# New instruction orders and PSUM tenants in a two-layer graph kernel, with ScalarE copying the aggregate

## The chip, the cores and the metric

The kernel runs on the 8 cores of one Trainium2 chip. Each core takes 8 of 64 graphs and runs the same program; no core talks to another. The metric is the device time of the slowest core in microseconds (us). Five queues of instructions run side by side on a core: TensorE (PE; PEld is its weight load), VectorE (DVE), ScalarE (ACT), GpSimd (POOL) and SyncE (SP, which here only issues DMAs). Each queue runs strictly in the order in which it is written, and they meet only at semaphores.

## What is computed

Every graph has 128 nodes with 128 features and a 128 x 128 adjacency matrix.

```python
h = relu(layernorm(x))
x = x + L0(h, adj)
h = relu(layernorm(x))
x = x + L1(h, adj)

def L0(h, adj):
    agg = epsilon * h + adj @ h
    t = silu(rmsnorm(agg @ W1 + b1))          # 128 -> 512
    return t @ W2 + b2                        # 512 -> 128

def L1(h, adj):                               # the adjacency is not used here
    c = relu(bn1(conv1(h)))                   # width 1
    xc = relu(bn2(conv2(c)) + h)              # width 17, 8 padding
    s = h @ w_se.T + b_se                     # 3 numbers a node
    A = exp(-pairwise_squared_distance(s))
    nmp = A @ relu(h @ w_msg.T + b_msg)
    return gru(concat(xc, nmp), h)            # r, z and n gates
```

## The kernel before

The 8 graphs of a core are handled as 4 pairs (index a, 0 to 3) in the first layer and as 2 groups of 4 graphs (index g) in the second. All four pairs and both groups are in flight at once; what runs when is set by five lists of calls, one for each engine's queue, at the end of each block of the kernel. Each call waits for the semaphores that it needs and raises one when done.

**First layer, for each pair.** DVE takes the layernorm's moments (`layernorm1`), POOL turns them into a scale and a shift (`layernorm1_scale`), ACT applies them (`layernorm1_relu`), PE multiplies by the adjacency (`aggregate`). The aggregate lies in PSUM and is copied to SBUF by `aggregated`, on DVE (L976 to L978). From it PE computes the four blocks of W1 (`w1`), and ahead of that the mean square of the result by way of the Gram matrix of W1: `gram_matrix` once, then `quadratic` (PE, then DVE), `mean_square` (PE), `mean_square_eps` (DVE), `inverse_rms` (POOL), `rms_rows` (PE), `inverse_rms_row` (ACT, `rms_row`). With that row DVE scales each block (`v_of`, L997), ACT takes silu (`silu_of`), PE applies W2 (`w2`), DVE adds x and b2 (`residual1`, L1003; the sum x + b2 is made by POOL in `x_plus_b2`).

**Second layer.** `layernorm2` (DVE), its scale (POOL), `layernorm2_relu` (ACT), a transpose on PE (`h2_by_features`). From here on products are made in three parts: a weight and an activation are each split into a rounded high part and a low part, and a product is high x high, low x high and high x low: a **triple** of matmuls at L333, L334 and L337. The high parts are made by ACT (`split_high`, `h2_high`, `conv1_high`), the low ones by DVE (`split_low`, L946, `h2_low`, `conv1_low`). Weights are split in lots: `layer1`, `conv2_a`, `conv2_b`, `tap_sums` (sums of neighbouring taps, made by `sum_taps`, L954) and `ih`. conv2 has 26 triples a group (`conv2_p0_tap`, `conv2_p1_tap`, `conv2_p2_tap`). Beside it run `seeds`, `distance_operands` (four ACT instructions a group), `distances`, `exponential` (whose first use loads another table into ACT), `masked` (DVE), `messages`, `message_sum`, `message_relu` and `gather`; then the gates (`r_of_h2`, `n_of_xc` and so on), two tanh, and a chain on DVE from `reset` to `output`. Results leave in three units: group 0, and the halves of group 1.

**PSUM.** There are 8 banks. Who lives in which bank is a table of constants (`FIRST_BANK` to `IN_BANK`, L59 to L72); a call that takes over a bank waits until its last tenant was read, by a wait written in PE's list ahead of the call.

**Loads.** SP issues all loads at the start, in one queue. b2 and b_msg come from two DMAs of their own that spread one row over all partitions (L320, L324). PE runs matmuls of constants (`keep_warm`) where it would have nothing to do.

Of the kernel before, what the change touches and what calls it, by code (L numbers as in the profile page):

```python
# [30 lines left out]
W_COLS = {"w1t": HC * (P + 1), "w1": HC * P, "w2": HC * P, "msg": P, "conv1": P, "se": P, "hh": 3 * P, "conv2": TAPS * P,  # L31
          "ih": 6 * P, "tap_sums": (TAPS - 1) * P // 2}
W_AT = {}
for _name in W_COLS:
# [5 lines left out]
LOADS = {"w1t": (W_AT["w1t"], W_AT["w1"]), "w1": (W_AT["w1"], W_AT["w2"]), "w2": (W_AT["w2"], W_AT["msg"]),  # L40
         "layer1": (W_AT["msg"], W_AT["conv2"]), "conv2_a": (W_AT["conv2"], CONV2_MID), "conv2_b": (CONV2_MID, W_AT["ih"]),
# [17 lines left out]
FIRST_BANK = (3, 5, 0, 1)  # L59
SECOND_BANK = (2, 4, 6, 7)  # L60
KEPT_BANK = (3, 2)
SEED_BANK = (0, 0)
MSG_BANK = (5, 0)
DIST_BANK = (0, 4)
NMP_BANK = (3, 0)
P1_BANK = (4, 7)
P0_P2_BANK = (3, 6)
R_BANK = (5, 3)
Z_BANK = (1, 5, 6)
HN_BANK = (3, 6)  # L70
IN_BANK = (4, 7)
GRAM_BANK, BIAS_BANK = 1, 0  # L72
# [6 lines left out]
def build(nc, lots, vectors, b_msg, b2, out):  # L79
    with ExitStack() as ctx:  # L80
# [3 lines left out]
        def sem(name):  # L84
            return ctx.enter_context(nc.semaphore(name))
# [5 lines left out]
        b_msg_sb = sb("b_msg_sb", [P, P])  # L91
        b2_sb = sb("b2_sb", [P, P])
# [78 lines left out]
        vec_loaded, b_msg_loaded, b2_loaded = sem("vec_loaded"), sem("b_msg_loaded"), sem("b2_loaded")  # L171
# [123 lines left out]
        def _(sp):  # L295
# [24 lines left out]
            sp.dma_start(b2_sb[:], b2.partition_broadcast(P)).then_inc(b2_loaded, 16)  # L320
# [3 lines left out]
            sp.dma_start(b_msg_sb[:], b_msg.partition_broadcast(P)).then_inc(b_msg_loaded, 16)  # L324
# [6 lines left out]
        def _(pe):  # L331
# [225 lines left out]
            keep_warm(3)  # L557
            gram_matrix()
            aggregate(0)
            keep_warm(3)  # L560
            quadratic(0)
            w1(0, 0)
            w1(0, 1)
            aggregate(1)
            keep_warm(1)
            mean_square(0)
            quadratic(1)
            w1(1, 0)
            aggregate(2)
            mean_square(1)  # L570
            rms_rows(0)
            w1(1, 1)
            quadratic(2)
            w1(0, 2)
            w1(0, 3)
            aggregate(3)
            mean_square(2)
            rms_rows(1)
            pe.wait_ge(b1_mean_sq_ready, 1)
            w1(2, 0)  # L580
            quadratic(3)
            w1(1, 2)
            w1(1, 3)
            rms_rows(2)
            pe.wait_ge(gram_ready, 1)
            w1(3, 0)
            mean_square(3)
            w1(3, 1)
            w1(2, 1)
            w2(0, 0)  # L590
            rms_rows(3)
            w2(0, 1)
            w2(1, 0)
            pe.wait_ge(x1_ready, 1)
            kept_by_features(0)
            w1(2, 2)
            w1(2, 3)
            w1(3, 2)
            w1(3, 3)
            w2(1, 1)  # L600
            keep_warm(4, conv1_ps(0))
            h2_by_features(0)
            kept_by_features(1)
            w2(2, 0)
            pe.wait_ge(x1_ready, 2)
            messages(0)
            w2(2, 1)
            conv1(0)
            h2_by_features(1)
            w2(3, 0)  # L610
            pe.wait_ge(x1_ready, 3)
            seeds(0)
            w2(3, 1)
            messages(1)
            pe.wait_ge(c1_ready, 1)
            kept_by_features(2)
            conv1(1)
            pe.wait_ge(kept_ready, 1)
            n_of_h2(0)
            h2_by_features(2)  # L620
            pe.wait_ge(x1_ready, 4)
            z_of_h2(0)
            pe.wait_ge(msg_sum_ready, 1)
            r_of_h2(0)
            seeds(1)
            pe.wait_ge(c1_ready, 2)
            conv2_p1_tap(0, 0)
# [726 lines left out]
```

## Time and profile before

| | us |
|---|---|
| median of 3 runs | 83.24 |
| lowest and highest run | 82.59 and 83.43 |
| the profiled execution | 83.16 |
| its span on the slowest core (core 4), first to last instruction | 81.4 |
| spans of the other seven cores | 80.1 to 80.6 |
| PE busy in the span (480 matmuls) | 73.4 |
| DVE, ACT and POOL busy | 52.5, 44.2 and 21.7 |

The time of an execution is the slowest core's span and some 1.8 us around it. Rows of the profile give a start, counted from the span's start, and a duration. A PE matmul's duration holds the tail of its pipeline, so that matmuls in a row overlap; how much work they are is read from the distance between starts, or from the chain, which counts them without overlap. One fp32 matmul appears as two entries (x2 for one call).

### The profile page before, as it was taken

The numbers are of one execution on the slowest core, as the hardware profiler recorded it, in microseconds if no ns is written. First come the engines' busy times: TensorE is split into PE (matmuls) and PEld (weight loads), VectorE is DVE, ScalarE is ACT, GpSimd is POOL, SyncE is SP. The second block draws the span as 40 slices with busy tenths as digits, with TensorE's granted clock in tenths as the row PEclk, the third lists the DMA queues.
The fourth block names the chain that finished last, engine by engine and source line by source line (L and its number), as shares of the span: only waits on it lengthen the run. The fifth ranks groups of instructions, "written<-read, shape, count | busy, mean of one in ns | idle before, by whom it ended". The sixth has DMA issues, their size and how long they took to land.

```text
span 81.4 us, 1548 instructions; the slowest of 8 cores (80.1 to 81.4 us)
## 1 busy us (share of the span) xinstructions
PE 73.4 (90%) x480; PEld 66.1 (81%) x480; DVE 52.5 (64%) x159; ACT 44.2 (54%) x88; POOL 21.7 (27%) x39
## 2 busy tenths in 40 slices
PE   2996998999989699999999999999999999999900
PEld 2773986988879597889899998999999998788800
DVE  4750878499999999989760238200269407968980
ACT  4312144649937749695999999900023523554510
POOL 3074749632966060412320002500000052000000
PEclk9999999999999999999999999999999999999995
DMA  0979896991000000000000000000000000000303
GB/s 9 186 112 314 253 239 41 314 378 65 8 0 0 0 0 0 4 0 0 8 0 0 0 4 0 8 0 0 0 4 0 0 8 0 0 0 0 129 0 129
DMA packets 3032, 4.50 MB, mean 55 GB/s; under 512 B 464, under 2 KB 2000, under 8 KB 3024
## 3 DMA queue, kind: packets, MB, share of 16 engines
q1 hardware_dynamic: 2880, 4.39, 20.7%
q8 instruction: 4, 0.07, 0.4%
q10 hardware_dynamic: 144, 0.01, 0.1%
q14 instruction: 4, 0.03, 0.1%
HBM read 3.88 MB, written 0.52 MB: 54 GB/s over the span
## 4 chain that ended last, share of the span: by engine, by line
PE 64%; DVE 14%; DMA 7%; issue 6%; ACT 3%; DVEq 1%; SPq 1%
PE bank L333 13%; PE bank L337 12%; PE bank L334 12%; DMA w_raw<-lots 7%; PE bank L408 5%; PE bank L399 4%; DVE w_lo L946 3%; PE bank L359 3%; PE bank L447 2%; PE bank L454 2%; PE bank L462 2%; DVE v L997 2%; PE bank L416 2%; PE bank L372 2%; PE bank L423 1%
## 5 line engine op out<-in xcount | busy, mean ns | idle before, releaser
L333 PE MATMUL bank<-c_hi,w_hi 128*128 128x248 f32 (+3 forms) x52 | 15.3, 294 | 0.0
L337 PE MATMUL bank<-c_lo,w_hi 128*128 128x248 f32 (+3 forms) x52 | 14.8, 284 | 0.0
L334 PE MATMUL bank<-c_hi,w_lo 128*128 128x248 f32 (+3 forms) x52 | 14.8, 284 | 0.0
L333 PEld LDWEIGHTS bank<-c_hi,w_hi 128*128 128x128 f32 x52 | 9.8, 189 | 0.3 <-issue 0.2
L1222 POOL TENSOR_TENSOR rstd<-var,minus_half 128x2 f32<-128x2 f32 x8 | 6.1, 764 | 14.7 <-DVE var L965 11.5
L334 PEld LDWEIGHTS bank<-c_hi,w_lo 128*128 128x128 f32 x52 | 9.8, 189 | 0.1
L337 PEld LDWEIGHTS bank<-c_lo,w_hi 128*128 128x128 f32 x52 | 9.8, 189 | 0.0
L750 ACT ACTIVATE v<-v,vec 128x256 f32<-128x256 f32 x16 | 7.4, 501 | 4.1 <-DVE v L997 4.1
L345 PE MATMUL bank<-warm_x,warm_w 128*128 128x512 f32 (+1 forms) x19 | 7.9, 558 | 1.6 <-DVE warm_w L1109 1.6
L399 PE MATMUL bank<-agg,w_raw 128*128 128x256 f32 x32 | 8.5, 382 | 0.0
L408 PE MATMUL bank<-w_raw,v 128*128 128x128 f32 x64 | 8.3, 275 | 0.0
L408 PEld LDWEIGHTS bank<-w_raw,v 128*128 128x128 f32 x64 | 7.9, 192 | 0.1
L1259 POOL TENSOR_TENSOR mix_even<-h,p 128x256 f32<-128x256 f32 x2 | 1.5, 764 | 23.3 <-ACT p L798 23.3
L1052 DVE SCALAR_TENSOR_TENSOR even_part<-bank,bn_scale,mix_even 128x256 f32<-128x256 f32 x2 | 1.0, 484 | 9.8 <-PE bank L337 7.2
L997 DVE SCALAR_TENSOR_TENSOR v<-bank,vec,rms_row 128x256 f32<-128x256 f32 x16 | 6.9, 473 | 0.0
L345 PEld LDWEIGHTS bank<-warm_x,warm_w 128*128 128x128 f32 x19 | 5.0, 292 | 2.4 <-DVE warm_w L1109 1.6
L946 DVE TENSOR_TENSOR w_lo<-w_raw,w_hi 128x544 fp32r<-128x544 f32 (+3 forms) x8 | 6.6, 839 | 0.0
L740 ACT ACTIVATE h<-x_in,shift,rstd 128x128 f32<-128x128 f32 x8 | 3.5, 485 | 5.3 <-POOL shift L1225 3.4
L399 PEld LDWEIGHTS bank<-agg,w_raw 128*128 128x128 f32 x32 | 5.7, 190 | 0.6
L794 ACT ACTIVATE kernel_a<-bank 128x512 f32<-128x512 f32 x2 | 1.2, 598 | 7.8 <-PE bank L454 7.8
L729 ACT CAST w_hi<-w_raw 128x1088 fp32r<-128x1088 f32 (+3 forms) x5 | 4.7, 954 | 0.9 <-DVE w_raw L954 0.9
L333 PE MATMUL bank<-h_hi,w_hi 128*128 128x256 f32 (+1 forms) x15 | 5.1, 341 | 0.0
(123 smaller groups left out, 170.6 us busy)
## 6 DMA issues: line engine op xcount, KB each, us to landing
w_raw<-lots SPq DMA_DIRECT2D x2, 544.0 KB, 10.4
w_raw<-lots SPq DMA_DIRECT2D x2, 384.0 KB, 9.2
x_in<-lots SPq DMA_DIRECT2D x4, 128.0 KB, 5.8
adj_in<-lots SPq DMA_DIRECT2D x4, 128.0 KB, 5.6
w_raw<-lots SPq DMA_DIRECT2D x2, 256.0 KB, 6.0
w_raw<-lots SPq DMA_DIRECT2D x1, 258.0 KB, 6.1
out<-tanh_z SPq DMA_DIRECT2D x1, 256.0 KB, 2.0
out<-tanh_z SPq DMA_DIRECT2D x2, 128.0 KB, 1.8
```

Source lines behind the costliest of these rows:

```text
L333: nc.tensor.matmul(out_ps, part(w_hi, name, block_), hi, start=first, stop=False)
L334: nc.tensor.matmul(out_ps, part(w_lo, name, block_), hi, start=False, stop=False)
L337: return nc.tensor.matmul(out_ps, part(w_hi, name, block_), lo, start=False, stop=last)
L345: nc.tensor.matmul(ps, warm_w[:], warm_x[:, 0:ps.shape[1]], start=True, stop=True)
L399: nc.tensor.matmul(hidden_ps(a, c), raw("w1", c), agg[:, a], start=True, stop=True).then_inc(w1_done[a], 1)
L408: last = nc.tensor.matmul(w2_ps(a)[:, graph(j)], v[:, a % 2, c, graph(j)], raw("w2", c), start=c == 0, stop=c == HC - 1)
L729: nc.scalar.copy(w_hi[:, split_cols(lot)], w_raw[:, SPLITS[lot]]).then_inc(hi_ready[lot], 1)
L740: nc.scalar.activation(h1[:, a % 2, j], x_in[:, a, j], ACT.Relu, bias=shift1[:, a, j:j + 1], scale=rstd1[:, a, j:j + 1]).then_inc(h1_ready, 1)
L750: nc.scalar.activation(v[:, a % 2, c], v[:, a % 2, c], ACT.Silu, scale=col(f"rms_{c}")).then_inc(silu_ready[a], 1)
L946: nc.vector.tensor_tensor(w_lo[:, at:at + n], w_raw[:, raw_at:raw_at + n], w_hi[:, at:at + n].bitcast(F32), ALU.subtract).then_inc(lo_read ...
L997: nc.vector.scalar_tensor_tensor(v[:, a % 2, c], hidden_ps(a, c), col(f"b1_{c}"), rms_row[:, a], ALU.add, ALU.mult).then_inc(v_ready[a], 1)
L1222: nc.gpsimd.tensor_tensor(rstd[:, a], var[:, a], minus_half[:], ALU.pow).then_inc(rstd_ready, 1)
```

## The change

It replaces the five lists and the table of banks, and changes three things beside them.

1. `aggregated` moves from DVE to ACT; it copies the same 128 x 256 block.
2. The order on every engine and the waits in PE's list that follow from the new banks are new. The low parts of late weights (`tap_sums`, `ih`) and part of the second layernorm's work stand later on DVE; the high part of `ih` stands later on ACT. The first pair's `aggregate` stands ahead of `gram_matrix`. `keep_warm` has 8 + 2 + 1 + 2 calls instead of 8 + 3 + 3 + 1 and 4 short ones. POOL's scale and shift of the layernorms become two calls that stand side by side.
3. b2 and b_msg become 128 columns of the weights, repeated over the partitions by the host, in the lots `w2` and `layer1`. Their two DMAs and two buffers go.

```diff
-W_COLS = {"w1t": HC * (P + 1), "w1": HC * P, "w2": HC * P, "msg": P, "conv1": P, ...
+W_COLS = {"w1t": HC * (P + 1), "w1": HC * P, "b2": P, "w2": HC * P, "b_msg": P, "msg": P, "conv1": P, ...
...
-FIRST_BANK = (3, 5, 0, 1)
-SECOND_BANK = (2, 4, 6, 7)
-KEPT_BANK = (3, 2)
...
-DIST_BANK = (0, 4)
-NMP_BANK = (3, 0)
...
-Z_BANK = (1, 5, 6)
-HN_BANK = (3, 6)
-IN_BANK = (4, 7)
+FIRST_BANK = (0, 1, 3, 1)
+SECOND_BANK = (7, 2, 6, 4)
+KEPT_BANK = (2, 7)
...
+DIST_BANK = (6, 6)
+NMP_BANK = (1, 6)
...
+Z_BANK = (0, 0, 3)
+HN_BANK = (7, 4)
+IN_BANK = (4, 1)
...
-            sp.dma_start(b2_sb[:], b2.partition_broadcast(P)).then_inc(b2_loaded, 16)
...
-            sp.dma_start(b_msg_sb[:], b_msg.partition_broadcast(P)).then_inc(b_msg_loaded, 16)
...
@@ scalar
+            def aggregated(a):
+                act.wait_ge(agg_done, a + 1)
+                nc.scalar.copy(agg[:, a], agg_ps(a)).then_inc(agg_ready, 1)
...
@@ vector
-            def aggregated(a):
-                dve.wait_ge(agg_done, a + 1)
-                nc.vector.tensor_copy(agg[:, a], agg_ps(a)).then_inc(agg_ready, 1)
...
@@ tensor, the list's end
             r_of_xc(1)
-            pe.wait_ge(p1_ready, 2)
+            pe.wait_ge(n_in_ready, 1)
+            n_of_h2(1)
+            pe.wait_ge(tanh_r_ready, 1)
             n_of_nmp(1)
-            pe.wait_ge(tanh_r_ready, 1)
+            kept_by_features(3)
+            n_of_xc(1)
+            pe.wait_ge(tanh_z_ready, 1)
             z_of_h2(1)
-            n_of_xc(1)
+            pe.wait_ge(tanh_r_ready, 2)
+            z_of_h2(2)
             z_of_nmp(1)
-            pe.wait_ge(conv_sum_ready, 2)
-            z_of_h2(2)
-            kept_by_features(3)
             z_of_nmp(2)
             z_of_xc(1)
             z_of_xc(2)
```

How the lists differ is shown at three places. Line numbers of the changed kernel are its own: its L996 is L997 of before, its L949 is L946, its L1002 is L1003, its L957 is L954.

DVE before, in the middle of the first layer: from the last aggregate copy (`agg`) over the low parts of both conv2 lots (`w_lo`, four pieces of 544 columns) and the tap sums (`w_raw`) to the first pair's residual (`x1`).

```order
L978 COPY agg<-bank7 128x256
L990 TENSOR_SCALAR mean_sq<-bank6,mean_sq_bias 128x2
L946 TENSOR_TENSOR w_lo<-w_raw,w_hi 128x544 x2
L985 SCALAR_TENSOR_TENSOR quad<-bank7,gram_bias,agg 128x256
L946 TENSOR_TENSOR w_lo<-w_raw,w_hi 128x544 x2
L990 TENSOR_SCALAR mean_sq<-bank7,mean_sq_bias 128x2
L997 SCALAR_TENSOR_TENSOR v<-bank5,vec,rms_row 128x256 x2
L997 SCALAR_TENSOR_TENSOR v<-bank4,vec,rms_row 128x256 x2
L954 TENSOR_TENSOR w_raw<-w_raw 128x1024
L1003 TENSOR_TENSOR x1<-bank3,x_b2 128x256
```

The same place in the change:

```order
L996 SCALAR_TENSOR_TENSOR v<-bank1,vec,rms_row 128x256
L984 SCALAR_TENSOR_TENSOR quad<-bank6,gram_bias,agg 128x256
L996 SCALAR_TENSOR_TENSOR v<-bank1,vec,rms_row 128x256
L996 SCALAR_TENSOR_TENSOR v<-bank2,vec,rms_row 128x256 x2
L957 TENSOR_TENSOR w_raw<-w_raw 128x1024
L984 SCALAR_TENSOR_TENSOR quad<-bank4,gram_bias,agg 128x256
L1002 TENSOR_TENSOR x1<-bank0,x_b2 128x256
```

The copy and the four pieces of `w_lo` are gone from between the second pair's `v` and the first residual; the tap sums still stand there. The pieces of conv2 now stand among the fourth pair's `v` and the first `c1_lo` (`conv1_low`), those of `tap_sums` and `ih` behind the first conv2 triples.

ACT in the first layer before: the applications of the layernorm (`h1`), the copy of the Gram matrix, the first high parts of weights (`w_hi`), the first rms rows and silus (`v`); each `h1` x2 is one pair.

```order
L740 ACTIVATE h1<-x_in,shift1,rstd1 128x128 x2
L733 COPY gram<-bank1 128x129
L740 ACTIVATE h1<-x_in,shift1,rstd1 128x128 x4
L729 CAST w_hi<-w_raw 128x640
L740 ACTIVATE h1<-x_in,shift1,rstd1 128x128 x2
L745 COPY rms_row<-bank2 128x256
L750 ACTIVATE v<-v,vec 128x256
L729 CAST w_hi<-w_raw 128x1088
```

The same place in the change, with three of the four copies of `agg`:

```order
L739 ACTIVATE h1<-x_in,shift1,rstd1 128x128 x2
L724 COPY agg<-bank7 128x256
L732 COPY gram<-bank1 128x129
L739 ACTIVATE h1<-x_in,shift1,rstd1 128x128 x2
L724 COPY agg<-bank2 128x256
L744 COPY rms_row<-bank7 128x256
L739 ACTIVATE h1<-x_in,shift1,rstd1 128x128 x2
L749 ACTIVATE v<-v,vec 128x256 x2
L724 COPY agg<-bank6 128x256
L739 ACTIVATE h1<-x_in,shift1,rstd1 128x128 x2
```

No `agg` stood on ACT, and no `w_hi` stands here any more. The third `h1` now stands behind the first rms row, the fourth behind the third copy.

ACT in the second layer before: the last distance operands (`dist_l`, `dist_r`) of group 0, conv1's results of the third pair, the table load and the first exponential (`kernel_a`).

```order
L789 ACTIVATE dist_l<-bank0,vec 32x512
L790 ACTIVATE dist_r<-bank0,vec 32x512
L773 ACTIVATE c1_hi<-bank6,bn_bias,bn_scale 128x2x2x64
L761 CAST h2_hi<-bank7 128x256
L778 ACTIVATE c1<-bank6,bn_bias,bn_scale 128x2x128
L765 COPY h2<-bank7 128x256
L794 ACT_TABLE_LOAD
L794 ACTIVATE kernel_a<-bank0 128x512
```

The table load and the first exponential in the change, with the last high part (`ih`) and the four distance operands of group 1 ahead of them:

```order
L728 CAST w_hi<-w_raw 128x768
L786 ACTIVATE dist_l<-bank1,vec 32x512
L787 ACTIVATE dist_r<-bank1,vec 32x512
L788 ACTIVATE dist_l<-bank1,vec 32x512
L789 ACTIVATE dist_r<-bank1,vec 32x512
L793 ACT_TABLE_LOAD
L793 ACTIVATE kernel_a<-bank6 128x512
```

They stood behind the operands of group 0, and now stand behind those of group 1, which need the last `seeds`.

## Rows read from the trace of the kernel before

**Rows 1.** Spans and granted clock of the slowest core and of a typical one

```profile
core 4: 81.4 us, clock 0.988
core 5: 80.4 us, clock 0.989
```

**Rows 2.** Core 4 by stretch: length, busy time (instructions) by engine, granted clock, DMA share, GB/s

```profile
16.00:24.00 8.00, 8.00 (x51) 7.01 (x51) 8.00 (x18) 5.35 (x10) 4.08 (x5) 1.00 0.33 127
24.00:32.00 8.00, 7.00 (x50) 6.15 (x49) 7.90 (x22) 5.87 (x14) 3.05 (x5) 1.00 0.00 0
39.25:72.00 32.75, 32.73 (x247) 31.19 (x245) 14.47 (x33) 18.63 (x34) 4.23 (x6) 1.00 0.01 2
```

**Rows 3.** Chain that ended last, core 4, in order of time: start, us, what

```profile
10.80 0.42 DVE agg L978
...
17.45 0.88 PE bank L399 x4
...
19.20 0.43 DVE agg L978
...
19.74 1.24 DVE w_lo L946 x2
...
21.32 1.07 DVE w_lo L946 x2
...
26.71 0.42 DVE x L1003
...
29.41 0.89 PE bank L408 x8
...
30.77 0.47 PE bank L416 x2
...
36.65 0.89 PE bank L408 x8
...
38.79 0.24 PE bank L334
```

**Rows 4.** PE at the Gram matrix, by time: core 4, then core 5 twice

```profile
7.76 2.09 PE L359 MATMUL bank<-w_raw 128*128 128x129 f32 x8 [0.67 <-DMA w_raw<-lots]
...
6.88 1.08 PE L359 MATMUL bank<-w_raw 128*128 128x129 f32 x8
...
9.87 0.67 PE L378 MATMUL bank<-agg,gram 128*128 128x256 f32 x2 [0.76 <-DVE agg L978]
```

**Rows 5.** Groups by line, shapes apart: count, busy us, mean ns, idle before

```profile
L978 DVE COPY agg<-bank 128x256 f32<-128x256 f32 x4 | 1.7, 420 | 0.8 <-PE bank L372 0.8
...
L745 ACT COPY rms_row<-bank 128x256 f32<-128x256 f32 x4 | 1.4, 361 | 1.1 <-PE bank L391 1.1
```

**Rows 6.** ACT by time: table load, first exponential, first and last operand of group 1

```profile
46.09 0.38 ACT L765 COPY h<-bank 128x256 f32<-128x256 f32 x1
46.48 1.28 ACT L794 ACT_TABLE_LOAD   x1
47.78 0.60 ACT L794 ACTIVATE kernel_a<-bank 128x512 f32<-128x512 f32 x1
...
50.10 0.66 ACT L787 ACTIVATE dist_l<-bank,vec 32x512 f32<-32x512 f32 x1
...
52.05 0.68 ACT L790 ACTIVATE dist_r<-bank,vec 32x512 f32<-32x512 f32 x1
```

**Rows 7.** DVE by time: the first mask

```profile
48.41 0.69 DVE L1042 TENSOR_TENSOR kernel_a<-kernel_a,adj_in 128x512 f32<-128x512 f32 x1 [1.34 <-ACT kernel_a L794]
```

**Rows 8.** One conv2 triple in the chain

```profile
41.38 0.12 PE bank L334
41.50 0.13 PE bank L337
41.63 0.13 PE bank L333
```

**Rows 9.** The end by time: last input of n, last matmul, last outputs

```profile
75.39 0.68 DVE L1081 SCALAR_TENSOR_TENSOR tanh_r<-tanh_r,bank 128x512 f32<-128x512 f32 x1
...
76.88 0.28 PE L337 MATMUL bank<-xc_lo,w_hi 128*128 128x256 f32 x1
...
78.34 0.76 DVE L1105 SCALAR_TENSOR_TENSOR tanh_z<-tanh_z,kept 128x256 f32<-128x256 f32 x2
```

**Rows 10.** Loads of b2: KB, us from issue to landing

```profile
b_sb<-b SPq DMA_DIRECT2D x1, 64.0 KB, 8.9
```

More of the change, by code:

```diff
@@ L28 @@
 SEEDS = 3
-W_COLS = {"w1t": HC * (P + 1), "w1": HC * P, "w2": HC * P, "msg": P, "conv1": P, "se": P, "hh": 3 * P, "conv2": TAPS * P,
+W_COLS = {"w1t": HC * (P + 1), "w1": HC * P, "b2": P, "w2": HC * P, "b_msg": P, "msg": P, "conv1": P, "se": P, "hh": 3 * P, "conv2": TAPS * P,
           "ih": 6 * P, "tap_sums": (TAPS - 1) * P // 2}
@@ L596, in _ @@
+            w2(1, 0)
+            mean_square(3)
+            w2(1, 1)
+            rms_rows(2)
+            w1(2, 0)
+            w1(2, 1)
+            rms_rows(3)
+            h2_by_features(0)
+            pe.wait_ge(x1_ready, 2)
+            w1(3, 0)
             w1(2, 2)
             w1(2, 3)
+            w1(3, 1)
             w1(3, 2)
+            messages(0)
             w1(3, 3)
[L600 to L603 removed]
@@ L604, in _ @@
[L604 to L612, printed above, removed]
-            w2(3, 1)
[L614 to L627, printed above, removed]
+            h2_by_features(1)
+            conv1(0)
+            w2(2, 0)
+            messages(1)
+            w2(2, 1)
+            conv1(1)
+            pe.wait_ge(x1_ready, 1)
+            z_of_h2(0)
+            pe.wait_ge(c1_ready, 1)
+            n_of_h2(0)
+            w2(3, 0)
+            pe.wait_ge(c1_ready, 2)
@@ new lines, in _ @@
+            conv2_p0_tap(0, 3)
+            h2_by_features(2)
+            conv2_p1_tap(0, 3)
+            conv2_p0_tap(0, 4)
+            pe.wait_ge(kept_ready, 1)
+            seeds(0)
+            h2_by_features(3)
+            conv2_p0_tap(0, 5)
+            seeds(1)
+            conv2_p0_tap(0, 6)
+            pe.wait_ge(x1_ready, 4)
+            messages(2)
+            conv2_p1_tap(0, 4)
+            conv2_p0_tap(0, 7)
+            conv1(2)
+            conv2_p1_tap(0, 5)
+            messages(3)
@@ L653, in _ @@
+            conv1(3)
+            conv2_p0_tap(0, 8)
+            conv2_p1_tap(0, 6)
+            conv2_p2_tap(0, 0)
+            conv2_p1_tap(0, 7)
+            pe.wait_ge(c1_ready, 3)
+            distances(0)
+            conv2_p2_tap(0, 1)
+            pe.wait_ge(msg_sum_ready, 2)
+            seeds(2)
+            conv2_p2_tap(0, 2)
+            pe.wait_ge(msg_sum_ready, 1)
+            conv2_p0_tap(1, 0)
+            conv2_p2_tap(0, 3)
+            conv2_p0_tap(1, 1)
             pe.wait_ge(c1_ready, 4)
@@ L901, in _ @@
             tanh_r_of(1)
+            n_of_h2(1)
             tanh_n_of(1)
@@ L1203, in _ @@
             gathered_low(1)
+            reset(0)
+            conv2_low(1)
             n_input(0)
-            conv2_low(1)
             h2_minus_n(0)
             z_part(0)
+            output(0)
             reset(1)
-            output(0)
             n_input(1)
```

347 lines of the change are left out of this document (164 added, 183 removed).

## The prediction

> **What bounds the kernel now.** I read the cores first [rows 1]: core 4 is the slowest at 81.4 us, the other seven need some 80.5 (core 5 stands for them), and the granted clock is full or nearly so (0.99 to 1.00). The reader is to see that one core sets the time and starts late. Then core 4 by stretch [rows 2]: from 16 to 32 us DVE is busy 8.00 and 7.90 of 8.00 us, and from 39.25 to 72 us PE is busy 32.73 of 32.75. So there are two regimes. In the first layer DVE's queue paces the others; from the middle of the second layer on PE has no gap, and what comes there is paid in full. The chain [rows 3] says the same: in the first layer it runs along DVE (two copies of the aggregate, four pieces of `w_lo`, the first residual `x`), then along PE for as long as PE has work.
>
> How much the first regime holds is counted on PE. Its work ahead of conv2's first triple in the changed order is, by the chain's rows without overlap [rows 3]: 16 `w1` at 0.44 (0.88 for two calls), 8 halves of `w2` at 0.89, and by like rows some 9.6 for the rest; 23.7 us in all. In the kernel before, PE has that same set of work behind it at about 39.3: the last `w2` ends at 37.5 [rows 3], 2.2 us of the set come later (a `messages`, a conv1, two 512-wide gate triples of 3 x 0.24), 0.4 of other work came earlier. From the Gram matrix's end, 9.85 [rows 4], to 39.3 are 29.4 us, so 5.7 us were waits and constant matmuls. No order can win more there.
>
> **The first layer: -3.0 us.** The change takes two kinds of work out of DVE's part of the chain. Two of the four copies of the aggregate stand in it, 0.42 and 0.43; the four pieces of conv2's `w_lo` stand in it with 1.24 and 1.07 [rows 3]. That is 3.2 us. The pieces are not gone: they stand later, among work whose results PE does not yet want, and the low parts of `tap_sums` and `ih` move beyond conv2's first triples, where DVE is busy 14.5 of 32.75 us [rows 2], so they cost nothing there. If that cover failed, conv2 would begin a piece later: 0.7 us.
>
> The copy lands on ACT. The row of an equal copy there (`rms_row`, 128 x 256 out of PSUM) is 361 ns, DVE's is 420 [rows 5], so the hand-over itself gains 0.06 a copy. The Trainium skill (ScalarE: Activation LUTs, Rules for kernel authors) would have elementwise work on VectorE, which it calls up to about three times as fast in bf16; this copy is fp32 out of PSUM, and the trace disagrees. By that rule each copy would cost 0.8 more on ACT, the four 3.4, and the time would be 84.3; the row leaves that no chance.
>
> What is late next is the order in which ACT now has things: the third `h1` waits behind the first rms row. Placed step by step on core 4, with these durations and 0.1 a hop, the first residual falls at 22.4 (before 26.7), the second pair's last `w2` at 23 (29.4), the first transpose at 26 (30.8) and conv2's first triple at 36.5 against 39.3 for the same work [rows 3]: -2.8. A typical core gains more: its Gram matrix ends at 8.0, but it then waited 0.76 for DVE's copy [rows 4], a wait that goes; there I get -3.6. Between the sum by rows, 3.2, and the two placements I take **-3.0**; the bounds are 0 and -5.7.
>
> **Exponential and gather: +0.8 us.** The first exponential now stands behind group 1's distance operands, which wait for the last `seeds`; `gather(0)` waits for it in PE's queue, and all later matmuls stand behind. From the end of that `seeds` ACT and DVE need: four operands, 2.63 us (from 50.10 to 52.73); table load and start, 1.30 (46.48 to 47.78); exponential 0.60 [rows 6]; mask 0.69 [rows 7]; three hops, 0.3: 5.5 us. PE has 13 triples to do meanwhile, at about 0.36 each [rows 8]: 4.7. So PE, which had no wait here, gets one of 0.8. Both ends: 0, if ACT is ready and hops are free, and 2.0, if ACT still has two instructions like the exponential ahead of it, 0.6 each, when that `seeds` ends.
>
> The load's price has a rule against it. Its row is 1.28 us, and the instruction ahead ends 0.01 before it, so nothing is drained around it [rows 6]. The Trainium skill (ScalarE: Activation LUTs, What ACT_TABLE_LOAD costs) adds a drain of 1.38 us to every switch; by it the wait would be 2.2 instead of 0.8. That is a rival below.
>
> **The end: -0.1 us.** The new waits in PE's list ahead of `n_of_h2(1)`, `n_of_nmp(1)`, `z_of_h2(1)` and `z_of_h2(2)` hold everything behind them on PE. By the placement each is met about 1 us before PE arrives, so I cost them at nothing; uncovered, the first would cost what it is late. From `n_of_xc(1)` to the last matmul PE has 2.1 us of work as against 2.0, and DVE's own row of steps (last input of n at 75.39, last output done at 79.10 [rows 9]) starts that much earlier against PE's end. Bounds: -0.3 and +0.8, the latter if group 0's four DVE steps ahead of `reset(1)` make the last input wait.
>
> **Smaller edits: 0.** Four DVE copies fewer change nothing beyond the above. b2's DMA of 64 KB goes [rows 10], b_msg's too, and the same bytes ride with the weights: the lot `w2` lands perhaps 0.2 us later, 5 us before its first use. Fewer constant matmuls only shorten waits (their price, if they were needed, is a rival). Bounds -0.1 and +0.3.
>
> **Sum.** -3.0 + 0.8 - 0.1 = -2.3 against the profiled execution of 83.16 (span 81.4, 1.76 around it): 80.9 us. It lies 0.08 under the median of 83.24, so I let 80.9 stand for the median. Without the late core it would be nearer 80; with it and -2.8 it is 81.1.
>
> **Rivals.**
> 1. *The front gives little.* The new lists tie pairs closer: each rms row is a round over PE, DVE, PE, DVE, POOL, PE and ACT, and three queues run in lockstep. If that costs 2 of the 3 us: 83.16 - 1.0 + 0.8 - 0.1 = 82.9, within 1% (about what a measurement of this kernel tells from no change). For it: POOL and ACT have little slack behind a dense DVE. Against it: DVE's part of the chain is a plain sum, and the removed pieces stand in it.
> 2. *The lower clock in the front.* The slower side. On core 4 the Gram matrix took 2.09, on core 5 1.08 [rows 4]: the same eight entries at half the pace, so at 1.2 instead of 2.4 GHz, though the granted clock of the rows stays 1.00. Core 4's PE had just waited 0.67. The change drops constant matmuls from both sides of this place. If the low pace lasts until the second pair's mean square, 4.5 us of PE work take 4.2 more, of which waits absorb 0.7: 80.9 + 3.5 = 84.4. It decides from some 3.1 us of work at the low pace on. Against it: core 5 kept the pace through a wait of 0.76. The Trainium skill (TensorE: Matmul & The Clock Gate, HAM oscillation) says that idle stretches between bursts bring the low clock back; the row of core 4 agrees, that of core 5 shows that such short ones need not.
> 3. *The front gives all.* Every wait goes, -5.7: 83.16 - 5.7 + 0.8 - 0.1 = 78.2. Against it: PE would have no gap from 9.85 on, while the first mean square and rms row are a serial round with little beside it.
> 4. *The drain.* The table load with the page's drain: 80.9 + 1.4 = 82.3. For it, only the page; against it, the row.
>
> **How the numbers follow.** My forecast, 79.6 to 82.2 by itself, gets 0.64; rival 1 0.14, rival 2 0.10, rival 3 0.08, rival 4 0.04. Faster by over 1% (under 82.4): the forecast, rivals 3 and 4: 0.76. Within 1%: rival 1, 0.14. Slower by over 1%: 0.10. The range of 79.0 to 83.6 leaves out most of rivals 2 and 3.
>
> **What would show it.** Right: the first residual near 22.4 and conv2's first triple near 36.5 on a late core, two us earlier on others; DVE with no `w_lo` of conv2 ahead of the first residual; PE idle 0.8 us just ahead of `gather(0)`, with the mask named; ACT's copy near 360 ns; no other wait of PE over 0.3 us behind conv2's start; the last output 1.9 us behind the last matmul. Wrong: gaps of PE between 10 and 36 us as large as before; a Gram matrix of 2 us on most cores; a wait at the gates at the end; a drain beside the table load.

## The result, and the profile after

| | before | after |
|---|---|---|
| median, lowest and highest run, us | 82.91 (82.58 to 83.43) | 78.25 (78.17 to 78.64) |
| ratio of the times, 95% interval | | 0.944 (0.937 to 0.951) |
| span of the slowest core, profiled execution | 81.4 (core 4) | 76.5 (core 6) |
| first `quadratic` on PE: median of the 8 cores, slowest core | 10.2, 11.54 | 8.6, 8.95 |
| last matmul on PE: median of the 8 cores, slowest core | 75.9, 76.88 | 71.8, 72.21 |

The change is 5.6% faster. The forecast of 80.9 had the sign right and half of the size: 2.3 us instead of 4.66. The measured time lies below the range.

The cores of after, to be read against [rows 1]; no core is late now.

```profile
core 4: 76.1 us, clock 0.993
...
core 6: 76.5 us, clock 0.997
```

Core 6, the slowest, by stretch, as in [rows 2]: length, busy time of PE, PEld, DVE, ACT and POOL, granted clock, DMA share, GB/s.

```profile
16.00:24.00 8.00, 8.00 (x63) 7.54 (x63) 6.98 (x24) 7.06 (x16) 4.41 (x8) 1.00 0.06 23
24.00:32.00 8.00, 8.00 (x56) 7.37 (x55) 8.00 (x20) 7.66 (x20) 2.40 (x3) 1.00 0.00 1
34.00:53.00 19.00, 19.00 (x161) 18.99 (x160) 9.49 (x23) 13.43 (x25) 3.07 (x6) 1.00 0.00 1
53.00:56.00 3.00, 2.21 (x19) 2.05 (x18) 1.97 (x4) 1.56 (x4) 0.00 (x0) 1.00 0.01 3
56.00:70.00 14.00, 14.00 (x85) 12.24 (x84) 8.55 (x15) 5.99 (x10) 1.46 (x2) 1.00 0.00 1
```

The first regime is gone. From 16 to 32 us DVE was busy 15.90 of 16.00 us and PE 15.00, with 101 instructions; now PE is busy 16.00 and does 119, and DVE is still busy 14.98, but PE no longer waits for it. By the page's chain it is PE that sets the end, nearly alone:

```profile
PE 88%; DVE 4%; issue 2%; ACT 1%; DVEq 1%
```

The aggregate and the first quadratic on PE before, core 4 (start, us, what):

```profile
9.64 1.06 PE L372 MATMUL bank<-adj_eps,h 128*128 128x128 f32 x4
...
11.54 0.59 PE L378 MATMUL bank<-agg,gram 128*128 128x256 f32 x2
```

PE of core 6 after, with the places that the prediction named:

```profile
6.46 1.05 PE L368 MATMUL bank<-adj_eps,h 128*128 128x128 f32 x4
7.30 1.29 PE L355 MATMUL bank<-w_raw 128*128 128x129 f32 x8
...
8.95 0.70 PE L374 MATMUL bank<-agg,gram 128*128 128x256 f32 x2
...
10.32 0.58 PE L380 MATMUL bank<-mean_w,quad 128*128 128x1 f32 x4 [0.22 <-DVE quad L984]
...
21.50 1.14 PE L404 MATMUL bank<-w_raw,v 128*128 128x128 f32 x8
...
23.78 0.38 PE L412 MATMUL bank<-eye,h_nodes 128*128 128x128 f32 x2
...
33.73 0.37 PE L329 MATMUL bank<-c_hi,w_hi 128*128 128x256 f32 x1
```

conv2's first triple stands at 33.73, where the kernel before has the same work behind it at about 39.3 (the prediction's count). These 5.6 us have two halves. The first quadratic comes 2.6 us earlier (11.54 to 8.95; 1.6 by the medians of the cores). From there to conv2 it takes 24.8 us instead of 27.8: 3.0 less. Only part of that second half was idle time in the rows: a matmul of 0.28 us starts 0.12 after the one ahead of it [rows 8], so a wait shorter than the 0.16 between them is no gap in a busy PE and is seen only in the distance between starts. The first two transposes show it: as a group they took 0.62 before and take 0.38 here.

What the change gives back is the stall at the first gather. ACT, then DVE, then PE:

```profile
48.60 0.68 ACT L786 ACTIVATE dist_l<-bank,vec 32x512 f32<-32x512 f32 x1 [3.47 <-issue]
...
50.57 0.68 ACT L789 ACTIVATE dist_r<-bank,vec 32x512 f32<-32x512 f32 x1
51.26 1.28 ACT L793 ACT_TABLE_LOAD   x1
52.56 0.60 ACT L793 ACTIVATE kernel_a<-bank 128x512 f32<-128x512 f32 x1
```

```profile
53.19 0.69 DVE L1041 TENSOR_TENSOR kernel_a<-kernel_a,adj_in 128x512 f32<-128x512 f32 x1 [1.30 <-ACT kernel_a L793]
```

```profile
53.98 1.13 PE L458 MATMUL bank<-kernel_a,msg 128*128 128x128 f32 x8 [0.79 <-issue]
```

And the end, against [rows 9]: the last output is done at 74.18, 1.69 behind PE's last matmul (72.49), before 1.94.

```profile
70.47 0.69 DVE L1080 SCALAR_TENSOR_TENSOR tanh_r<-tanh_r,bank 128x512 f32<-128x512 f32 x1
...
72.21 0.28 PE L333 MATMUL bank<-xc_lo,w_hi 128*128 128x256 f32 x1
...
73.43 0.75 DVE L1104 SCALAR_TENSOR_TENSOR tanh_z<-tanh_z,kept 128x256 f32<-128x256 f32 x2
```

Of three kernels in the next section the executions lie too far apart for an interval, because in many of them some core runs a stretch at a lower pace; of these it is the typical core that is compared.

### The profile page after: what moved, and what is told of

The parts are those of the page before. It is cut to its first block, busy times and chain, and to the rows that moved or that the text cites. A ratio compares the mean times of both kernels' runs of the same rounds, so it can differ in the third digit from the quotient of the medians.

```text
span 76.5 us, 1534 instructions; the slowest of 8 cores (75.5 to 76.5 us)
## 1 busy us (share of the span) xinstructions
PE 69.8 (91%) x474; PEld 64.0 (84%) x474; DVE 49.9 (65%) x155; ACT 46.1 (60%) x92; POOL 20.8 (27%) x39
## 4 chain that ended last, share of the span: by engine, by line
PE 88%; DVE 4%; issue 2%; ACT 1%; DVEq 1%
PE bank L330 14%; PE bank L333 14%; PE bank L329 14%; PE bank L404 10%; PE bank L395 9%; PE bank L341 6%; PE bank L368 3%; PE bank L374 3%; PE bank L458 3%; PE bank L450 2%; PE bank L443 2%; PE bank L380 2%; PE bank L355 1%; PE bank L419 1%; PE bank L387 1%
## 5 line engine op out<-in xcount | busy, mean ns | idle before, releaser
L341 PE MATMUL bank<-warm_x,warm_w 128*128 128x512 f32 x13 | 6.3, 618 | 1.6 <-DVE warm_w L1108 1.6
L996 DVE SCALAR_TENSOR_TENSOR v<-bank,vec,rms_row 128x256 f32<-128x256 f32 x16 | 7.0, 478 | 0.1
L949 DVE TENSOR_TENSOR w_lo<-w_raw,w_hi 128x544 fp32r<-128x544 f32 (+3 forms) x8 | 6.2, 784 | 0.9 <-ACT w_hi L728 0.9
L341 PEld LDWEIGHTS bank<-warm_x,warm_w 128*128 128x128 f32 x13 | 3.6, 295 | 2.2 <-DVE warm_w L1108 1.6
L755 ACT ACTIVATE h_nodes<-x,shift,rstd 128x128 f32<-128x128 f32 x8 | 3.5, 486 | 3.1 <-POOL shift L1231 3.1
L1226 POOL TENSOR_TENSOR rstd<-var,minus_half 128x2 f32<-128x2 f32 x4 | 2.8, 703 | 9.0 <-DVE var L968 9.0
L333 PE MATMUL bank<-h_lo,w_hi 128*128 128x256 f32 (+1 forms) x15 | 4.8, 318 | 0.0
```

The lines of the kernel that those rows point to most:

```text
L333: return nc.tensor.matmul(out_ps, part(w_hi, name, block_), lo, start=False, stop=last)
L341: nc.tensor.matmul(ps, warm_w[:], warm_x[:, 0:ps.shape[1]], start=True, stop=True)
L755: nc.scalar.activation(h2_nodes[:, a, j], x1[:, a, j], ACT.Relu, bias=shift2[:, a, j:j + 1], scale=rstd2[:, a, j:j + 1]).then_inc(h2_nodes ...
L949: nc.vector.tensor_tensor(w_lo[:, at:at + n], w_raw[:, raw_at:raw_at + n], w_hi[:, at:at + n].bitcast(F32), ALU.subtract).then_inc(lo_read ...
L996: nc.vector.scalar_tensor_tensor(v[:, a % 2, c], hidden_ps(a, c), col(f"b1_{c}"), rms_row[:, a], ALU.add, ALU.mult).then_inc(v_ready[a], 1)
L1226: nc.gpsimd.tensor_tensor(rstd2[:, a], var2[:, a], minus_half[:], ALU.pow).then_inc(rstd2_ready, 1)
```

## The experiments

"Typical" is the median core of an execution, "slowest" the slowest one, each the median over the executions. Kernels a_ are the changed kernel with something undone, kernels b_ the kernel before with something done. The kernel before had 82.41 to 83.04 in these series (typical 80.05 to 80.25, slowest 80.6 to 81.3).

| run | time, us | ratio to before, 95% interval | typical, slowest |
|---|---|---|---|
| the change | 78.25 | 0.944 (0.937 to 0.951) | 76.1, 76.5 |
| a_gram_first | 78.60 | 0.952 (0.943 to 0.960) | 76.3, 76.9 |
| a_bcast | 78.63 | 0.957 (0.951 to 0.963) | 76.2, 76.9 |
| a_exp_early | 77.18 | 0.937 (0.928 to 0.946) | 74.9, 75.4 |
| a_wlo_early | 80.67 | 0.976 (0.970 to 0.983) | 78.4, 78.9 |
| a_dve_copy | 81.11 | 0.984 (0.977 to 0.992) | 79.0, 79.4 |
| a_dve_copy_early | 82.74 | none | 79.3, 80.9 |
| a_quad_late | 83.36 | 1.011 (1.005 to 1.016) | 79.8, 81.5 |
| a_quad_late_warm | 81.08 | 0.980 (0.973 to 0.987) | 78.3, 79.3 |
| a_no_warm | 82.28 | none | 76.6, 80.5 |
| b_act_copy | 82.94 | 0.996 (0.991 to 1.002) | 79.5, 81.2 |
| b_late_lo | 81.73 | 0.989 (0.982 to 0.996) | 79.2, 80.0 |
| b_act_copy_late_lo | 82.75 | 0.998 (0.994 to 1.003) | 79.4, 81.0 |
| b_two_warm | 82.27 | 0.992 (0.987 to 0.997) | 79.4, 80.5 |
| b_three | 84.69 | 1.032 (1.024 to 1.040) | 81.7, 82.9 |
| b_four | 82.75 | none | 79.4, 81.0 |

### Undoing one part of the change

**a_gram_first**

```diff
-            aggregate(0)
             gram_matrix()
+            aggregate(0)
```

> The changed kernel with one thing undone: gram_matrix stands ahead of aggregate(0) on PE again, and gram_copy ahead of aggregated(0) on ACT. Theory 1 (the change won most of what my prediction missed at the start, by putting the first aggregate into the time in which PE waits for W1's transposed weights, and nothing behind it has slack): the first quadratic moves from 8.1-8.9 us to 9.0-9.8 us, every later step by the same 0.8, and the time from 78.25 to 79.0; with a Gram matrix at half pace on some core up to 80. Theory 2 (the start doesn't matter, constant matmuls and other waits take it up; the gain is DVE's order alone): the first quadratic comes later, conv2's first triple does not, 78.2 to 78.4.

The first quadratic moved from 8.6 to 8.8 by the medians of the cores (8.95 to 9.38 on the slowest), the time by 0.35, with an interval that overlaps the change's. Both theories missed: theory 1's 0.8 did not come, and 78.60 is over theory 2's 78.4. On a typical core the order of these two is not what the start gained; on a late one it is worth some 0.4.

**a_dve_copy**

```diff
-                nc.scalar.copy(agg[:, a], agg_ps(a)).then_inc(agg_ready, 1)
+                nc.vector.tensor_copy(agg[:, a], agg_ps(a)).then_inc(agg_ready, 1)
...
             layernorm1(1)
+            aggregated(0)
...
             layernorm1(3)
+            aggregated(1)
...
             v_of(0, 3)
+            aggregated(2)
...
             v_of(1, 2)
+            aggregated(3)
```

> The changed kernel with the four aggregate copies back on DVE, each behind the layernorm or v calls near which it stood before. Theory 1 (my prediction's sum, where a copy is 0.4 of DVE's queue): DVE is busy 5.6 of 8 us from 8 to 16 and 7.0 of 8 from 16 to 24, so about half of the 1.7 us is taken up by its idle time; 78.25 + 0.8 = 79.1. Theory 3 (the copy's place behind layernorm1(1), which waits for the second pair's x, is what holds the start): the first copy starts at about 8.5 instead of 7.1-7.5, the first quadratic at 9.0-9.5 instead of 8.1-8.9, and the later copies add theirs, 79.5 to 80.3. Theory 2' (only the instruction's own price counts, 0.06 a copy): 78.5.

81.11: 2.9 us lost, more than the 1.7 us that four copies take. PE's waits on the slowest core (us in total, times, longest):

```profile
PE bank L374 <- DVE agg L973: 2.6, 4, 1.1
```

All four quadratics wait for the copy, which waits in DVE's queue for its turn. On a typical core the first quadratic is not where it is lost (median 8.8); theory 3 named the wrong copy, and my prediction's 0.4 a copy was too little.

**a_wlo_early**

```diff
@@ scalar
             aggregated(3)
+            split_high("conv2_a")
             silu_of(1, 0)
             silu_of(1, 1)
+            split_high("conv2_b")
...
@@ vector
             v_of(1, 3)
+            split_low("conv2_a", 0, 2)
+            split_low("conv2_a", 1, 2)
             sum_taps()
             quadratic(3)
+            split_low("conv2_b", 0, 2)
+            split_low("conv2_b", 1, 2)
             residual1(0)
...
```

> The changed kernel with the four low parts of conv2's weights early again on DVE: two ahead of sum_taps, two ahead of the first residual (and their high parts early on ACT). Theory 1 (the low parts ahead of the first residual hold the first layer): the first residual goes from 19.5-20.2 to about 22.3 us, conv2's first triple from 33.7 to 35.5-36.5, the time to 80.0-81.0. Rival (PE has other w1 and w2 blocks meanwhile, and DVE is relieved later by the same 2.7 us, so it comes out even): 78.2 to 78.6, with the first residual late and conv2's first triple near 33.8.

80.67, 2.4 us lost. The first residual came at 22.70 and conv2's first triple at 36.17 on the slowest core, both near theory 1's numbers; in PE's waits stands the round that the pieces hold up (us in total, times, longest):

```profile
PE bank L387 <- POOL rms L1235: 1.4, 2, 0.9
```

Here the prediction's 2.3 for the four pieces comes close, though the run moves two high parts on ACT as well, and what these cost was not separated.

**a_exp_early**

```diff
-            distance_operands(1)
             exponential(0)
+            distance_operands(1)
```

> The changed kernel with one ACT call moved: exponential(0), with its table load, ahead of distance_operands(1). Theory (my prediction's term of 0.8: the four operands stand between the last seeds and the exponential, and gather(0) waits for it): ACT was idle from 45.1 to 48.6 there, so load and exponential fit into that gap; PE's wait of 0.8 ahead of gather(0) goes, 78.25 to 77.45. Rival (another wait takes its place: the mask stands behind even_products(0), at 51.9, or the next products wait for the second operands): the wait stays at 0.4 or more, 77.9 to 78.3.

77.18, the best of all kernels here: 1.07 below the change. Load and exponential fill ACT's idle time, and of PE's waits only these are left (slowest core):

```profile
45.15 1.28 ACT L793 ACT_TABLE_LOAD   x1
46.44 0.60 ACT L793 ACTIVATE kernel_a<-bank 128x512 f32<-128x512 f32 x1
48.60 0.68 ACT L786 ACTIVATE dist_l<-bank,vec 32x512 f32<-32x512 f32 x1 [1.56 <-issue]
```

```profile
PE bank L341 <- DVE warm_w L1108: 1.6, 1, 1.6
PE bank L380 <- DVE quad L984: 0.2, 1, 0.2
```

The gain is over the 0.79 of the row, in part because the matmul ahead of the stall counts as busy for its tail: it started at 52.92, its follower was due 0.12 later, and the gather came at 53.98, which makes 0.94.

**a_bcast**

```diff
+            sp.dma_start(b2_sb[:], b2.partition_broadcast(P)).then_inc(b2_loaded, 16)
             load_weights("conv2_a")
             load_weights("conv2_b")
             load_weights("ih")
+            sp.dma_start(b_msg_sb[:], b_msg.partition_broadcast(P)).then_inc(b_msg_loaded, 16)
...
```

> The changed kernel with b2 and b_msg loaded again by two DMAs of their own into two buffers, at their old places in SP's queue. My prediction's term for this (0, bounds -0.1 to 0.3): 78.25, within 0.3. Rival (the two DMAs' small packets delay conv2's lots or x_plus_b2, which now comes early on GpSimd): first residual later than 19.5, 78.8 to 79.5.

78.63, typical core 76.2: between the two. On some cores the lots behind b2 land later, as on core 4 here, where DVE's sum of the taps waits:

```profile
18.93 1.22 DVE L961 TENSOR_TENSOR w_raw<-w_raw 128x1024 f32<-128x1024 f32 x1 [0.85 <-DMA w_raw<-lots]
```

The columns are worth 0.1 on the typical core and some 0.4 on the slowest. The prediction's bounds were a gain of 0.1 and a loss of 0.3, so the slowest core's gain lies outside; the intervals of the two kernels just touch.

### Doing one part alone

**b_act_copy**

```diff
-                nc.vector.tensor_copy(agg[:, a], agg_ps(a)).then_inc(agg_ready, 1)
+                nc.scalar.copy(agg[:, a], agg_ps(a)).then_inc(agg_ready, 1)
```

> The kernel before with the aggregate's copy on ACT and nothing else changed. Theory (what counts of a copy on DVE is its place in a queue, not its 0.4 us: the first one stood behind layernorm1(1) and six small derived_vectors calls until 9.3 us): the first quadratic goes from 10.1 to about 9.1 us and the time from 83.0 to 81.5-82; the four low parts still hold the middle. My prediction's sum (two copies of the chain, 0.42 and 0.43): 82.1, without the first quadratic coming a microsecond earlier. Rival (the low parts behind take up whatever is won): 82.8 to 83.2.

The first quadratic moved from 10.2 to 8.5 by the medians, so this move makes the whole gain of the start on a typical core; but the time stayed (the typical core gained 0.6, the slowest nothing). On PE the next wait took the place of the one removed, 1.16 to 1.61 us on seven cores, and behind it the granted clock of core 7 fell (second fence: 12 to 16 us, 0.66):

```profile
12.57 0.58 PE L384 MATMUL bank<-mean_w,quad 128*128 128x1 f32 x4 [1.61 <-DVE quad L989]
```

```profile
12.00:16.00 4.00, 3.43 (x16) 3.16 (x17) 1.85 (x4) 2.56 (x6) 2.01 (x4) 0.66 0.90 309
```

DVE's first quad stands behind layernorm1(2) and layernorm1(3), whose x lands late. What I expected, 81.5 to 82, fell; the rival's reason (the low parts) was not it either.

**b_late_lo** (the four pieces of conv2's low parts behind the first residual, those of `tap_sums` and `ih` behind conv1's)

```diff
             mean_square_eps(2)
-            split_low("conv2_a", 0, 2)
-            split_low("conv2_a", 1, 2)
             quadratic(3)
-            split_low("conv2_b", 1, 2)
-            split_low("conv2_b", 0, 2)
```

> The kernel before with the low parts of conv2's weights moved behind the first residual on DVE (where those of tap_sums and ih stood, which move behind conv1's), and nothing else changed. My prediction's sum for these pieces (1.24 and 1.07 of the chain): first residual 2.3 us earlier, 83.0 to 80.7. Theory from the run with the pieces put back (which lost 2.4): the same, 80.6. Rival (the order of before has other waits right behind, so that a part is given back at conv2's start): 81.5 to 82.5.

81.73, and 0.9 on the typical core: in the rival's range. Alone, the move gives under half of the 2.3.

**b_act_copy_late_lo** (both diffs above)

> Both of these in the kernel before: the copy on ACT and the late low parts. If the two add up: 83.0 - 1.2 - 2.3 = 79.5, and what is left to the changed kernel's 78.25 (plus the 0.8 that it gives back at the first gather) is worth 2 us and comes from the new order on PE. If one hides the other: 80.7. If they make up all of the front's gain: 77.5, with no wait of PE at the gather.

Typical core 79.4, where each alone has 79.5 and 79.2: the two do not add up, they hide each other. The time is over all three that I expected. In 8 of 10 executions some core showed a mean granted clock under 0.982.

**a_dve_copy_early**

```diff
             epsilon_identity()
+            aggregated(0)
             layernorm1(1)
...
```

> The changed kernel with the copies on DVE, but each put ahead of the calls that it waited behind in the run before (ahead of layernorm1(1), of layernorm1(3), of derived_vectors and of three v). Theory (place, not engine: in that run PE waited 0.42, 0.98, 1.08 and 0.16 us for the copy ahead of the quadratics): waits of 0.3 or less each, 78.25 + 0.6 = 78.9. Rival (DVE's queue has no room for 1.7 us more): 80 to 81, as with the later places.

Typical core 79.3, no better than with the later places. Now PE waits 1.3 us in the first `w2` for ACT's silu, which waits for DVE's v. So place and room are the same thing: DVE has no room for 1.7 us there. Behind that wait the granted clock of three cores fell (core 3 had 0.50 from 22 to 24 us), which makes the slowest core's 80.9.

**b_three** (the diffs of b_act_copy and b_late_lo, and this one)

```diff
             layernorm1(1)
-            derived_vectors()
-            layernorm1(2)
-            layernorm1(3)
             gram_bias_of()
             quadratic(0)
             mean_square_eps(0)
+            layernorm1(2)
+            layernorm1(3)
```

> The kernel before with four moves and PE's list unchanged: the copy on ACT, the late low parts, and on DVE quadratic(0) and mean_square_eps(0) ahead of layernorm1(2) and layernorm1(3), and derived_vectors behind mean_square_eps(1). Theory A (in the two runs on the kernel before, PE still waited 0.9 to 2.0 us ahead of the first mean_square for DVE's quad, which stands behind layernorm1(2) and (3), and these wait for x; what held the front is the place of single calls in DVE's queue): that wait goes, the typical core from 79.4 to about 77, the time to 79, and no core falls to the lower clock. Theory B (the rest of the front's gain is the order of PE's list and of ACT's): the wait goes, but the next round is met a little later: typical core 78.5 to 79, time 80 to 81.

Slower than before, which neither theory had. The wait for the quad went, and PE's old list, which has `aggregate(2)` early, now waits for the third pair's h1 (core 7):

```profile
16.79 0.78 PE L372 MATMUL bank<-adj_eps,h 128*128 128x128 f32 x4 [1.84 <-ACT h L744]
```

Behind that wait the granted clock fell (16 to 20 and 20 to 24 us on core 7); in this execution all eight cores have a mean under 0.98:

```profile
16.00:20.00 4.00, 2.65 (x13) 2.41 (x14) 2.11 (x10) 2.90 (x7) 2.92 (x6) 0.76 0.34 128
20.00:24.00 4.00, 4.00 (x21) 3.42 (x21) 2.49 (x7) 2.94 (x6) 0.75 (x2) 0.82 0.00 0
```

How much of the loss is the clock and how much the order was not separated here.

**a_quad_late** (the reverse in the changed kernel)

```diff
             layernorm1(1)
+            layernorm1(2)
+            layernorm1(3)
             gram_bias_of()
             bias_terms()
             quadratic(0)
             mean_square_eps(0)
-            layernorm1(2)
-            layernorm1(3)
```

> The changed kernel with one thing undone: on DVE layernorm1(2) and layernorm1(3) stand ahead of gram_bias_of, bias_terms, quadratic(0) and mean_square_eps(0) again. Theory A: DVE's first quad goes from 9.0 to about 11.5 us (their x lands late), PE waits some 2 us ahead of the first mean_square, every later step by as much: typical core from 76.1 to 78, the time to 80.2; and since waits of that length brought a core to a granted clock of 0.6 in the runs before, the slowest core 1 to 2 us more, 81 to 82. Rival (PE's later waits are none, but ACT and POOL have room, so that the layernorms' earlier end is given back): 78.5 to 79.

83.36, worse than both kernels. PE of core 2, by time and then by stretch:

```profile
12.07 0.89 PE L380 MATMUL bank<-mean_w,quad 128*128 128x1 f32 x4 [2.57 <-DVE quad L984]
```

```profile
12.00:18.00 6.00, 5.93 (x19) 5.12 (x20) 1.17 (x4) 1.52 (x4) 3.09 (x6) 0.52 0.67 226
```

The wait is as long as expected; the clock that follows it nearly doubles the loss, as a_quad_late_warm below shows.

### The clock

**a_no_warm**

```diff
             bias_squares()
-            keep_warm(2, bank[5][:])
             aggregate(0)
             gram_matrix()
-            keep_warm(1, bank[5][:])
             quadratic(0)
-            keep_warm(2, bank[5][:])
```

> The changed kernel without the five calls of keep_warm behind bias_squares; the eight at the start stay. Nothing of the reference is left out. Theory C (a wait of PE of about 1 us early in the program can bring a core's granted clock to its lower level for some us; my rival 2): PE is idle for about 1.0, 0.4 and 1.0 us, the typical core stays at 76.1 or comes earlier by up to 0.2, but in most executions some core shows a granted clock of 0.6 to 0.7 over 3 to 7 us and is 1.5 to 3 us longer: time 79.5 to 81. Rival (such short waits are without effect, as on core 5 of before): 78.0 to 78.3.

Theory C's mechanism holds, at a higher price than its 79.5 to 81. One execution had 79.16, the other nine 81.98 to 83.38, and in each of the nine one to three cores had spans of 79.6 or more, other ones from execution to execution. From 10 to 18 us of the profiled execution, cores 0, 5 and 7 (one fence each):

```profile
10.00:18.00 8.00, 7.33 (x24) 5.83 (x23) 3.72 (x17) 2.97 (x8) 3.53 (x7) 0.50 0.76 255
```

```profile
10.00:18.00 8.00, 7.33 (x26) 5.81 (x24) 3.73 (x17) 2.31 (x7) 3.14 (x6) 1.00 0.79 266
```

```profile
10.00:18.00 8.00, 8.00 (x51) 6.95 (x52) 7.50 (x31) 6.40 (x17) 6.61 (x11) 1.00 0.78 257
```

Core 0 does half the matmuls of core 7 at a granted clock of 0.50, the 1.2 GHz level; core 5 does as few, though its row says 1.00. The Trainium skill (TensorE: Matmul & The Clock Gate, HAM oscillation) says that idle stretches between bursts bring the low clock back; core 0's row agrees, and core 7, with waits of 0.52, 0.36 and 0.67 us against 0.45, 0.36 and 0.67 on core 5, shows that not each core pays.

**a_quad_late_warm** (the diff of a_quad_late, and this one)

```diff
             quadratic(0)
-            keep_warm(2, bank[5][:])
+            keep_warm(8, bank[5][:])
             mean_square(0)
```

> The run with the first quad late on DVE (83.36), with eight constant matmuls instead of two ahead of the first mean_square, so that PE is busy through the wait. Theory (of its 5.1 us over the changed kernel some 2.2 to 2.6 are the late quad and the rest is the lower granted clock on some cores): no core under a granted clock of 0.98, the typical core 78.3 (the cores that kept the clock in that run had 77.5 to 78.6), the slowest 78.8, time 80.6. Rival (the lower clock is not set off by PE's wait): cores at 0.95 as before, 83.4; or the constant matmuls themselves take the time, over 81.5.

81.08 instead of 83.36, no core of the profiled execution under 0.988, typical core 78.3 as expected. So of the 5.1 us that the late quad costs, 2.3 go with the clock and 2.8 with the order, if the six added constant matmuls cost nothing themselves.

**b_two_warm** (the diff of b_act_copy_late_lo, and this one)

```diff
             aggregate(1)
-            keep_warm(1)
+            keep_warm(5)
             mean_square(0)
```

> The kernel before with the copy on ACT and the late low parts (82.75, in 8 of its 10 executions a core under 0.982), and five constant matmuls instead of one ahead of the first mean_square, where PE waited 0.9 to 2.0 us. Theory: the typical core stays at about 79.2, the slowest falls from 80.9 to 79.8, time 81.6. Rival (the clock isn't set off by this wait, or the first quad is so late that it doesn't matter): 82.7.

82.27, slowest core 80.5 instead of 81.0, the typical one unchanged: half of what I expected, and the intervals of the two overlap. A core under 0.982 stood in 4 of 10 executions instead of 8. Filling the wait helps the clock and does not make the two moves pay.

**b_four** (b_three with the first layer's part of PE's, ACT's, DVE's and GpSimd's lists in the changed kernel's order; PE's part)

```diff
             quadratic(0)
+            keep_warm(3)
+            mean_square(0)
             w1(0, 0)
-            w1(0, 1)
             aggregate(1)
-            keep_warm(1)
-            mean_square(0)
+            w1(0, 1)
+            rms_rows(0)
             quadratic(1)
...
```

> The kernel before with the first-layer part of all four lists (PE, ACT, DVE, GpSimd) in the changed kernel's order, as far as its banks and its second layer allow; banks, second layer, loads of b2 and b_msg, and gram_matrix ahead of aggregate(0) stay as before. Theory B (the front's gain is one of the lists together: each single move only hands the wait to the next list): no wait of PE over 0.5 us before the first w2, the first w2 at 17 to 18 instead of 22, the typical core 77 to 78, time 79 to 80. Rival (the gain also needs the new banks and the new order of the second layer, whose transposes and residuals tie the pairs): first w2 at 18, but conv2's first triple at 38 or later, time 80.5 to 82.

Theory B fell. Of the rival, conv2's first triple came as late as it said (38.4 to 39.6), its first `w2` at 18 did not come, and the times (81.48 to 84.34) lie at and over its 80.5 to 82. PE's longest waits on core 2 are short:

```profile
PE bank L391 <- POOL rms L1235: 0.7, 1, 0.7
PE bank L447 <- ACT h L769: 0.4, 1, 0.4
PE bank L378 <- ACT agg L729: 0.3, 1, 0.3
```

Yet the typical core stays at 79.4. The first `w2` came at 20.1 to 21.3 (my list has two pairs' `w1` ahead of it; the change has it at 16.7 to 17.6). From core 2's first quadratic to its last matmul it takes 65.9 us; a_exp_early takes 62.2 on its slowest core. Counted by starts, of these 3.7 us 1.0 are waits with a name, 0.9 constant matmuls, and the rest, 1.8 by subtraction, waits too short for a row. The first layer's lists alone do not carry the gain.

## Why the prediction was right in direction and short in size

**What bounds the kernel.** Two regimes, and 5.7 us at most to be won behind the Gram matrix: right. From its end (row end) to the end of the same work it took 29.4 us before and 25.1 now, 4.3 less; another 1.3 came from its earlier end (9.85 to 8.59).

**The first layer, -3.0: the step that failed.** It measured -5.6 on the slowest core. I counted from the Gram matrix's end on a core that starts late, and took that start over unchanged ("with the late core"). Ahead of the first quadratic stand 2.6 us, for which the sum had only the first copy's 0.42. From the first quadratic on it measured 3.0. That this equals my 3.0 is in part luck: the sum's parts do not add (below), and the first copy, which it subtracted whole, still stands between aggregate and quadratic, on ACT. The milestones show a like offset: first residual 20.16 (I said 22.4), second pair's last `w2` 21.50 (23), first transpose 23.78 (26), conv2 33.73 (36.5).

On a typical core the start gained about 1.6, because the first copy left its place behind layernorm1(1) and six small calls of DVE: b_act_copy shows that, 10.2 to 8.5. I had seen a wait of 0.76 there [rows 4] and counted it for a typical core alone; what the copy is worth I priced at 0.06 a hand-over and 0.4 of the queue. Core 4, the slowest, had no such loss, for its DVE sat idle for the aggregate ahead of the copy:

```profile
10.80 0.42 DVE L978 COPY agg<-bank 128x256 f32<-128x256 f32 x1 [0.43 <-PE bank L372]
```

There the 2.6 are of another make. Counted by starts against core 6 of the change, the Gram matrix began 0.5 earlier (7.76, 7.30), lasted 0.8 less (1.88, 1.05; at half the pace before), and the quadratic stood 0.6 behind it instead of 1.9, since the aggregate (at half the pace too on core 4) and its copy now stand ahead of the Gram matrix or beside it. No core is that late in the four executions of the change (slowest core 76.4 to 76.8), though a_quad_late, with the same start, has a Gram matrix of 1.93 on core 4. I wrote that the time without the late core would be nearer 80, and kept it.

The four low pieces, 2.3: near where they are put back with their high parts (2.4), wrong as a term that stands alone (0.9). The parts do not add: undone singly (a_dve_copy, a_wlo_early, a_quad_late) they cost 2.9, 2.4 and 5.1 us, the last with 2.3 of clock, together more than twice what the whole change gives; in the kernel before, the first two done singly give 0.6 and 0.9 on the typical core. Each list waits for the others, so taking one wait away hands PE to the next.

**ACT's copy.** 368 ns, 361 expected, and 420 on DVE before [rows 5]; the 0.8 a copy that the prediction worked out from a rule, and gave no chance, did not come. Its row:

```profile
L724 ACT COPY agg<-bank 128x256 f32<-128x256 f32 x4 | 1.5, 368 | 3.1 <-PE bank L368 3.1
```

**Exponential and gather, +0.8.** Right to 0.01 in the row, with the mechanism named, and 1.07 when it is undone. No drain: the load starts 0.01 behind the operand's end and the exponential 0.02 behind the load's, so rival 4 is out.

**The end, -0.1.** -0.25, within its bounds; no wait of PE at the gates.

**Smaller edits, 0.** A gain of 0.1 to 0.4 from the loads. The constant matmuls that are left are needed (a_no_warm), which this term had only as a rival.

**The rivals.** Rival 3 (all waits go, 78.2) had 0.08 and came out, with 0.22 us of waits in PE's rows left between the Gram matrix and conv2. My reason against it, a serial first round with little beside it, is true, but the new lists put `w1`, the second aggregate and two constant matmuls there. That its time is hit to 0.05 is part luck: 4.3 of its 5.7 us came behind the Gram matrix, the rest is the earlier start. Rival 2 (the lower clock) did not befall the change, but it is real: five constant matmuls fewer bring it about. Rival 1 (the front gives little) did not befall the change, but the copy alone and the copy with the late low parts in the kernel before, where the next wait took the place of the one removed.

**Open.** Which share of the gain belongs to the new banks and which to the second layer's order was not separated; b_four only shows that the first layer's lists without them, in the form that I gave them, do not have it. Why one core falls to the lower pace and its neighbour with the same waits does not, no run here shows.

## What to carry to other kernels

Count a moved instruction by its place as well as by its length: what stood ahead of it in its queue, and who waited behind it, can be worth several times its own duration (here 1.6 us at the start for a copy of 0.42), and it shows in the end only where the queues behind are free too. Where several in-order queues pace one another, price a new order as a whole, from the first wait of the program on; here a part undone in the new order cost more than the same part done in the old one gave. And read a wait of TensorE twice, once as time and once as a risk to the clock behind it, and put other work into it, constant matmuls if there is nothing better.

## What the runs showed of the hardware

- A core ran its matmuls at half the pace for most of 8 us while the profile's granted clock read 1.00 (core 5 of a_no_warm: 26 entries where core 7 has 51). The count of instructions in a stretch tells it, the clock row need not.
- In a_no_warm core 0 stayed at a granted clock of 0.50 from 8 to 18 us, with PE busy for 8.97 of these 10.
